# Edge lists of 128 rows, parts of 8, 10 and 7 groups, and two self products moved, in a graph layer with experts

**Profiler page.** The page is one execution under the profiler, slowest core; times in us unless marked ns, Lnnn a source line. Parts: engine busy times, 40 slices in busy tenths (PEclk is TensorE's granted clock), DMA queues, the critical chain, the costliest instruction groups (busy, mean ns, idle before and its releaser), DMA issues.

```text
span 1990.5 us, 37179 instructions
## 1 busy us (share of the span) xinstructions
PE 1724.4 (87%) x9369; PEld 1364.7 (69%) x9369; DVE 1357.9 (68%) x3962; ACT 1108.2 (56%) x3403; POOL 1332.2 (67%) x1106
## 2 busy tenths in 40 slices
PE   7789987999988889998898989899776789989994
PEld 5666655766666667776676666677455689878894
DVE  7766766777768767776787667767567846346666
ACT  4446654666556656655565655656544545545562
POOL 5088788788888888878888887878400716677531
PEclk9999986999989989998999989989798989999997
DMA  9889965778677767878777778766367725545466
GB/s 262 253 195 213 199 154 127 170 171 179 169 169 172 174 157 177 177 167 172 170 171 169 168 163 174 167 144 144 101 172 196 188 77 156 158 134 152 135 180 197
DMA packets 311613, 336.93 MB, mean 169 GB/s; under 512 B 132622, under 2 KB 259802, under 8 KB 311405
## 3 DMA queue, kind: packets, MB, share of 16 engines
q1 hardware_dynamic: 171862, 187.74, 38.2%
q0 software_dynamic: 130720, 138.83, 30.9%
q10 hardware_dynamic: 8823, 7.99, 1.3%
HBM read 253.32 MB, written 79.99 MB: 167 GB/s over the span
## 4 chain that ended last, share of the span: by engine, by line
PE 52%; DVE 13%; DMA 13%; POOL 9%; issue 7%; DVEq 2%; ACT 2%; SPq 2%; ACTq 1%; POOLq 0%
PE bank L835 50%; DMA wexp<-func_rows,a_src 7%; POOL wexp L771 6%; DVE acc L1985 4%; DMA g_all<-sorted_d 2%; POOL sorted_d L783 2%; DVEq L1985 1%; PE bank L1169 1%; DVE attr_s L1621 1%; DMA work<-mix_rows 1%; SPq L473 1%; SPq L469 1%; DMA rel_oh<-rel_d 1%; DVE work L1821 1%; PE bank L1002 1%
## 5 line engine op out<-in xcount | busy, mean ns | idle before, releaser
L771 POOL DMA_INDIRECT wexp<-func_rows,a_src x850 | 1063.7, 1251 | 316.8 <-issue 191.3
L1985 DVE SCALAR_TENSOR_TENSOR acc<-acc,corr,bank 125x257 f32 x850 | 403.3, 474 | 287.7 <-PE bank L835 237.1
L835 PE MATMUL bank<-wexp,onehot 125*125 125x257 f32 x1700 | 562.5, 428 | 20.4 <-DVE acc L1985 18.3
L835 PEld LDWEIGHTS bank<-wexp,onehot 125*125 125x125 f32 x1700 | 311.4, 202 | 101.0 <-ACT onehot L1363 32.0
L1355 ACT ACTIVATE onehot<-iota_r,a_rel 125x125 f32<-125x125 f32 x850 | 332.6, 391 | 71.3 <-PE bank L835 70.9
L1363 ACT ACTIVATE onehot<-onehot,a_p 125x125 f32<-125x125 f32 x850 | 330.8, 389 | 41.0 <-DVE a_p L1947 40.9
L783 POOL DMA_INDIRECT sorted_d<-acc,work x100 | 122.0, 1220 | 212.2 <-ACT acc L1425 122.1
L835 PE MATMUL bank<-g_all,wexp 128*128 128x128 f32 x1840 | 230.3, 279 | 8.3 <-issue 6.0
L835 PEld LDWEIGHTS bank<-g_all,wexp 128*128 128x128 f32 x1840 | 219.6, 195 | 10.3 <-issue 7.5
L835 PE MATMUL bank<-w_s,work 128*125 128x256 f32 x800 | 210.5, 385 | 4.3 <-ACT work L1346 3.4
L835 PE MATMUL bank<-work,w_s 128*128 128x250 f32 x800 | 212.1, 388 | 0.0
(11 more groups left out here) (305 smaller groups left out, 2575.0 us busy)
## 6 DMA issues: line engine op xcount, KB each, us to landing
rel_oh<-rel_d SPq DMA_DIRECT2D x50, 531.2 KB
attr_s<-in_attr SPq DMA_DIRECT2D x100, 224.0 KB
sorted_d<-spare SPq DMA_DIRECT2D x72, 257.0 KB, 7.5
work<-in_x SPq DMA_DIRECT2D x71, 224.0 KB
g_all<-sorted_d SPq DMA_DIRECT2D x115, 128.5 KB
work<-xnT_d SPq DMA_DIRECT2D x59, 250.0 KB
wexp<-func_rows,a_src POOLq DMA_INDIRECT x850
g_all<-y_d SPq DMA_DIRECT2D x32, 224.0 KB
```

Of the source, the lines that this page charges most:

```text
L771: pool.indirect_dma_start(ring[:, n % RING, :], None, func_rows, bass.IndirectOffsetOnAxis(ap=a_src[:, n // CS, n % CS:n % CS + 1], axis=0 ...
L835: return pe.matmul(o, l, r, start=first, stop=last_, **kw)
L1985: v.scalar_tensor_tensor(to, to, corr[:, k % 2, y:y + 1], bank[stepping[n % 3]][0:R, 0:D + 1], ALU.mult, ALU.add).then_inc(s("summed"), 1)
```

**Starting point.**

| | before |
|---|---|
| time, median of 3 runs (range) | 1999.99 us (1994.4 to 2000.56) |
| profiled execution's own time, and its span | 1992.28 us, 1990.5 us |
| granted TensorE clock, mean | 0.934 |
| busy PE, DVE, ACT, POOL | 87%, 68%, 56%, 67% |
| busy PE from 600 to 1000 us | 355.07 us of 400 |
| source-row gathers (L771), x850 | 1063.7 us, mean 1.251 us |
| step products (L835, 125x257), x1700 | 562.5 us, mean 0.428 us |
| sums (L1985), x850 | 403.3 us, mean 0.474 us |

**Computes.**

```python
xn = _layernorm(x, axis=-1)
# gnn: z = h @ W_func.T; e = leaky_relu([z[src], z[dst], w] @ W_att.T)
#      alpha = exp(e - max over the target) / sum over the target
#      agg = segment_sum(alpha * z[src], dst); h_new = h @ W_self.T + agg (h where no edge); h + relu(h_new)
# mix: linear attention with 8 heads, layernorm, 1024-wide feed-forward, layernorm
x = x + gnn(xn, edge_attr_64, node_vec1, src, dst) + mix(xn)
# ffn: router 256 -> 128 -> 6, best two of softmax, three 256x256 layers per expert
x = x + ffn(_layernorm(x, axis=-1))
```

**Change tried.** Lists have 128 edges, so that 784 lists (the last ones filled up with edges to a node that does not exist) need 833 steps instead of 850; the tables of lists become 119x7 instead of 85x10, and all tiles with an edge on a partition have 128 partitions. The three parts have 8, 10 and 7 groups instead of 9, 10 and 6, and the second part's routing begins three tiles sooner. The self products of groups 0 and 1 are issued on PE before the wait for the loop's last sum, into other banks.

```diff
-LISTS = E // R
-KEYS = 8
-STEPS = 850
-QS, CS = 85, 10
-JH = CS // 2
-LROW = CS * R
+LEN = 128
+LISTS = 784
+KEYS = 7
+STEPS = 833
+QS, CS = 119, 7
+JH = 4
+LROW = CS * LEN
...
-ZS = STEPS // GROUPS
+ZS = RUN
+STRAY = 10 ** 6
...
-ALL_PIECES = LISTS // CHUNK * PIECES
+CHUNKS = E // (R * CHUNK)
+ALL_PIECES = CHUNKS * PIECES
 FIRST = 4
-PIECE_AT = [None] * FIRST + [2 * p - 43 for p in range(FIRST, 8)] + [8 * p - 86 for p in range(8, ALL_PIECES)]
+PIECE_AT = [None] * FIRST + [2 * p - 43 for p in range(FIRST, 8)] + [39 * p // 5 - 85 for p in range(8, ALL_PIECES)]
...
-PACK = 9
+PACK = 5
...
-PARTS = (9, 10, 6)
-ROUTE0 = (None, 0, 11)
+PARTS = (8, 10, 7)
+ROUTE0 = (None, -3, 11)
...
+SELF_IN = (0, 6) + tuple(2 + 2 * (g % 2) for g in range(2, GROUPS))
...
-        iota_r = sb("iota_r", [R, R])
+        iota_r = sb("iota_r", [LEN, R])
...
-        ring = wexp[0:R, :].rearrange("p (t n) -> p t n", n=ROW)
+        ring = wexp[0:LEN, :].rearrange("p (t n) -> p t n", n=ROW)
...
-        rel_oh = sb("rel_oh", [128, RUN * R + 3], BF16, stack=place)
-        onehot = sb("onehot", [R, AHEAD, R], stack=place)
+        rel_oh = sb("rel_oh", [128, RUN * LEN], BF16, stack=place)
+        onehot = sb("onehot", [LEN, AHEAD, R], stack=place)
...
-                load("rel_in", rel_oh[:, 0:RUN * R], rel_d[RUN * k:RUN * (k + 1)].rearrange("t e -> (t e)")[None, :].to_broadcast([128, RUN * R]))
+                load("rel_in", rel_oh[:], rel_d[RUN * k:RUN * (k + 1)].rearrange("t e -> (t e)")[None, :].to_broadcast([128, RUN * LEN]))
...
-                    pool.indirect_dma_start(d_[:, c * R:(c + 1) * R], None,
-                                            s_.rearrange("(t e) -> t e", e=R), at).then_inc(s("sd_in"), 16)
+                    pool.indirect_dma_start(d_[:, c * LEN:(c + 1) * LEN], None,
+                                            s_.rearrange("(t e) -> t e", e=LEN), at).then_inc(s("sd_in"), 16)
...
-                    for b in blocks_of_part(2)[2 * z:2 * z + 2]:
+                    for b in blocks_of_part(2)[2 * PARTS[2] * z // BACK:2 * PARTS[2] * (z + 1) // BACK]:
...
-                    last = mm(k_look[:, PART * z:PART * (z + 1)], rel_oh[0:R, z * R:z * R + 128], s2_p[:, c * QS + q, :], True, True)
+                    last = mm(k_look[:, PART * z:PART * (z + 1)], rel_oh[0:R, z * LEN:(z + 1) * LEN], s2_p[:, c * QS + q, :], True, True)
...
-                        last = mm(pr_(2 + 2 * (g % 2))[:, j, :], c_xnT[k][:, c, j * R:(j + 1) * R], wself_s[:, c, :], c == 0, c == 1)
+                        last = mm(pr_(SELF_IN[g])[:, j, :], c_xnT[k][:, c, j * R:(j + 1) * R], wself_s[:, c, :], c == 0, c == 1)
...
+            pe.wait_ge(s("wself"), 2)
+            pe.wait_ge(s("m_z2"), GROUPS)
+            self_part(0)
+            self_part(1)
             pe.wait_ge(s("summed"), STEPS)
-            pe.wait_ge(s("wself"), 2)
             for i in range(GROUPS + 5):
-                if i < GROUPS:
+                if 2 <= i < GROUPS:
...
-            v.wait_ge(s("wexp_in"), 16 * LOADS_LATE)
-            for i in range(-3, ALL_TILES):
-                if i + 3 < ALL_TILES:
-                    stage(i + 3, 0, g_w1, "g_h1", "g_w1")
-                if 0 <= i + 2 < ALL_TILES:
-                    stage(i + 2, 1, g_w2, "g_h2", "g_w2")
-                if i < 0:
-                    continue
-                tile_rows(i)
-                if TILE0[1] <= i + 3 < ALL_TILES:
-                    row_numbers(i + 3)
-                for b in after_tile(i):
-                    combine(b)
-                if i == 22:
-                    number_rows(1, True)
-                if i == 40:
-                    number_rows(2, True)
+            def routed(i):
...
+            v.wait_ge(s("wexp_in"), 16 * LOADS_LATE)
+            for i in range(-3, ALL_TILES):
+                if i + 3 < ALL_TILES:
+                    stage(i + 3, 0, g_w1, "g_h1", "g_w1")
+                if 0 <= i + 2 < ALL_TILES:
+                    stage(i + 2, 1, g_w2, "g_h2", "g_w2")
+                if i < 0:
+                    routed(i)
+                    continue
+                tile_rows(i)
+                if TILE0[1] <= i + 3 < ALL_TILES:
+                    row_numbers(i + 3)
+                for b in after_tile(i):
+                    combine(b)
+                if i == 18:
+                    number_rows(1, True)
+                if i == 40:
+                    number_rows(2, True)
+                routed(i)
...
-        x=a["x"], src=a["src"], dst=a["dst"], attr=a["edge_attr_64"],
+        x=a["x"], src=c(np.concatenate([a["src"], np.zeros(LISTS * LEN - E, a["src"].dtype)])),
+        dst=c(np.concatenate([a["dst"], np.full(LISTS * LEN - E, STRAY, a["dst"].dtype)])), attr=a["edge_attr_64"],
...
```

More of the change, by code:

```diff
@@ L83 @@
 INDEX_AT, BLOCKS_AT = 17, 6
+HALF = (slice(0, JH * QS), slice(JH * QS, STEPS))
 PRODUCTS = [(kind, g, j) for i in range(1, GROUPS + 1) for kind, g, j in
@@ L153, in build @@
           bq, b1, bkv, rowvecs, rw1, rb1, rw2, rb2, ew1, ew2, ew3, eb1, eb2, eb3, b2col, out):
-    assert STEPS >= LISTS + BLOCKS - 1 and QS * CS == STEPS
+    assert LISTS * LEN >= E and STEPS >= -(-E // LEN) + BLOCKS - 1 and QS * CS == STEPS
     ctx = ExitStack()
@@ L171, in build @@
         func_rows = nc.dram_tensor("func_rows", (N, ROW), F32).ap()
-        ew_d = nc.dram_tensor("ew_d", (LISTS, R), F32).ap()
+        ew_d = nc.dram_tensor("ew_d", (LISTS, LEN), F32).ap()
         blk_d = nc.dram_tensor("blk_d", (STEPS,), I32).ap()
-        rel_d = nc.dram_tensor("rel_d", (STEPS, R), BF16).ap()
-        reset_d = nc.dram_tensor("reset_d", (STEPS, R), F32).ap()
+        rel_d = nc.dram_tensor("rel_d", (STEPS, LEN), BF16).ap()
+        reset_d = nc.dram_tensor("reset_d", (STEPS, LEN), F32).ap()
         pre_d = nc.dram_tensor("pre_d", (TABLES, 1 + STEPS), F32).ap()
@@ L213, in build @@
         sc = sb("sc", [R, BLOCKS])
-        blk_pk = sb("blk_pk", [1, GROUPS * PACK], I32)
+        blk_pk = sb("blk_pk", [1, RUNS * PACK], I32)
         acc = sb("acc", [R, BLOCKS * (D + 1)])
@@ L227, in build @@
         after_reset = after_lr + LROW + 4
-        spread = acc[0:BLOCKS, after_reset:after_reset + CS * QS // 2].bitcast(BF16)
-        after_spread = after_reset + CS * QS // 2 + 1
+        spread = acc[0:BLOCKS, after_reset:after_reset + (STEPS + 1) // 2].bitcast(BF16)[:, 0:STEPS]
+        after_spread = after_reset + (STEPS + 1) // 2 + 1
         s2_c = acc[0:BLOCKS, after_spread:after_spread + 2 * R].rearrange("p (k n) -> p k n", k=2)
@@ L340, in build @@
         blk_f = wexp[0:1, 3500:3500 + STEPS]
[L341 to L345, removed]
+        blk_s = wexp[0:1, 4360:4360 + RUNS * PACK]
+        assert FB * 2 * ROW <= 1600 and 4360 + RUNS * PACK <= RING * ROW
+        rowt = sb("rowt", [RUN, 2, LEN + 1])
+        ew_w = sb("ew_w", [WIN, 2, LEN])
         row_of, sel = sb("row_of", [WIN, 2, RUN]), sb("sel", [WIN, 2, RUN])
@@ L348, in build @@
         frel = sb("frel", [R, 2, RUN])
-        k_u = sb("k_u", [R, RUN])
-        k_e, k_f, k_b = sb("k_e", [RUN, R]), sb("k_f", [RUN, R]), sb("k_b", [RUN, R])
+        k_u = sb("k_u", [LEN, RUN])
+        k_e, k_f, k_b = sb("k_e", [RUN, LEN]), sb("k_f", [RUN, LEN]), sb("k_b", [RUN, LEN])
         k_m, k_rows, k_mi = sb("k_m", [1, 2, 1 + RUN]), sb("k_rows", [1, 3, RUN]), sb("k_mi", [RUN, 1])
-        k_cm, corr, a_p = sb("k_cm", [R, RUN]), sb("corr", [R, 2, RUN]), sb("a_p", [R, 2, RUN])
+        k_cm, corr, a_p = sb("k_cm", [R, RUN]), sb("corr", [R, 2, RUN]), sb("a_p", [LEN, 2, RUN])
         place = ExitStack()
@@ L360, in build @@
         ksbd = sb("ksbd", [128, 2, 128], stack=place)
-        a_src = sb("a_src", [R, QS, CS], I32, stack=place)
-        a_rel = sb("a_rel", [R, QS, CS], stack=place)
+        a_src = sb("a_src", [LEN, QS, CS], I32, stack=place)
+        a_rel = sb("a_rel", [LEN, QS, CS], stack=place)
         s2_p = sb("s2_p", [R, CS * QS, PART], BF16, stack=place)
-        rel_oh = sb("rel_oh", [128, RUN * R + 3], BF16, stack=place)
-        onehot = sb("onehot", [R, AHEAD, R], stack=place)
+        rel_oh = sb("rel_oh", [128, RUN * LEN], BF16, stack=place)
+        onehot = sb("onehot", [LEN, AHEAD, R], stack=place)
         place.close()
@@ L461, in build @@
         chain = bank[2]
-        k_look, k_far, k_moved = chain[:, 0:PART * RUN], chain[0:R, 64:64 + RUN], chain[0:R, 96:96 + RUN]
-        k_turn, k_ends, k_col = chain[0:RUN, 128:128 + R], chain[0:1, 256:256 + 2 * RUN], chain[0:RUN, 300:301]
+        k_look, k_far, k_moved = chain[:, 0:PART * RUN], chain[0:LEN, 64:64 + RUN], chain[0:R, 96:96 + RUN]
+        k_turn, k_ends, k_col = chain[0:RUN, 128:128 + LEN], chain[0:1, 256:256 + 2 * RUN], chain[0:RUN, 300:301]
         @block.sync
@@ L475, in _ @@
             with nc.allow_non_contiguous_dma(reason="one index of each pair of edge tiles"):
-                load("dlast_in", dlast[:], dst.rearrange("(p k e) -> p k e", k=KEYS, e=R)[:, :, R - 1:R]
```

(64 more changed lines are left out.)

6 lines of the change are left out of this document (3 added, 3 removed).

**After the run.** New time over old: 0.953, so faster.

The changed kernel took 1905.5 us (median of 4, 1897.6 to 1909.5) beside 1997.5 us of the kernel before on the same chip: a ratio of 0.953, 95% interval 0.950 to 0.957, so 4.7% faster. The forecast of 1935 us had the direction right and the gain too small: 65 us were forecast from 2000 us, and 92 measured. The measured time lies at the lower edge of the stated range, 1905 to 1985 us.

What follows compares the result with a forecast made beforehand. GpSimd's gathers were taken to pace the edge loop, with PE the limit after the change. Terms 45 + 8 + 14 + 6 - 5 = 68 us took 2000 to about 1932, stated as 1935 us, range 1905 to 1985.

Steps and rivals of the forecast that it cites:

- 45 us for waits: Edge loop: of VectorE's 54.5 us waiting for gathered runs between 300 and 1400 us, 45 us would be saved.
- 8 for the head: Head, before the steps: 51 gathers run back to back; issuing them faster would save 8 us.
- 14 for steps: End of the loop, behind the last mix group: the 17 steps dropped, at 0.84 us each, would save 14 us.
- 6 for self products and parts: Start of group pass: self products save 3.4 us; shorter first part starts tiles some 3 us sooner; together 6 us.
- 5 for the last part: Kernel's end: last part has 14 blocks for 12, so a fourth round of loads and sums costs 5 us.
- GpSimd sets the pace: Edge loop: GpSimd's 850 gathers, one every 1.56 us, never rest and set the pace, although PE is about 90% full.
- 128 rows are issued faster: Edge loop gathers: if they behave like writes (1.19 us with 125 rows, 0.99 with 128), the period could be 1.3 us.
- The rival: Gathers cost in proportion to rows, 1.24 us; with busier queues and the fourth round, 2008 us; chance of slower 0.03.
- a fuller PE would have a lower clock: Edge loop: PE's clock may suffer and its other waits stay, so 45 us were counted, not all of 54.5.
- A fuller PE seldom gives all back: Whole kernel: the reason for taking 1935 us instead of the summed forecast of about 1932 us.

**Why the prediction fell short.**

The main cause of the measured 92 us is the row count of the gathers: GpSimd issued a gather of 125 rows in 1.21 us (median; mean 1.25) and one of 128 rows in 0.95 us (mean 0.99), and in the kernel before it issued them one behind the other, with a gap of 0.3 us and no longer wait between 300 and 1400 us. With gathers of 128 rows put alone into the old kernel it took 1939.7 us instead of 1995.5. With gathers and products of 125 rows put back into the changed kernel, which leaves the last three edges of each list out, it took 1984.7 us instead of 1905.5.

The forecast added up 45 us for waits, 8 for the head, 14 for steps and 6 for self products and parts, less 5 for the last part: 68 us. What fell short is told term by term.

- **That GpSimd sets the pace though PE is nearly as full: right.** The period of 1.56 us that it read is the mean issue of 1.25 us and the gap of 0.3 us. A step of the loop took less, 1.51 us in the mean, because the sums began 79 us behind the first gather and ended 41 us behind the last one, the last 24 of them 0.84 us apart. With 833 steps and 125 rows the step was again 1.51 us.
- **That 128 rows are issued faster, read from a write of 128 rows that took 0.99 us beside one of 125 that took 1.19 us: right.** The gather came out at 0.95 us. The rival, a cost in proportion to the rows, would have given 1.24 us and is refuted.
- **The gain from the faster gather, 45 us for waits and 8 us for the head: near in sum, by luck.** The padded gathers alone gave 56 us. But the first sum did not come sooner (179.1 us before, 183.5 us with padded gathers, 181.4 us in the changed kernel), so nothing was won in the head; the loop itself got 55 us shorter, 10 more than the 45. The two errors cancel.
- **Nothing counted for products of 128 rows: this is the first step that failed.** The prediction had no term for them, and even feared that a fuller PE would have a lower clock. Padding the products of the old kernel from 125 to 128 rows, with weight zero in the last three, took another 17 us off (1939.7 to 1922.8 us). A product takes 380 ns in the middle either way; the granted clock in the loop rose from 0.94 to 0.96, that is, fewer stretches ran at 1.2 GHz and more at 2.4 GHz, while PE's waits added up to the same (104 and 107 us). Why the clock rose is open. "A fuller PE seldom gives all back" had the sign of the clock wrong: over the loop it went from 0.93 before to 0.97 after, with PE busy for 88% of it before and 92% after.
- **17 steps at 0.84 us, 14 us: the second step that failed.** They were priced at the pace of the last sums before the loop's end, behind the last mix group. With gathers and products of 128 rows in both, the loop of 833 steps took 23.5 us less than that of 850, and the step's time stayed 1.42 us, so the 17 steps were worth the mean pace (17 x 1.42 = 24 us). The run of sums 0.84 us apart at the loop's end shrank from 24 sums to 12. Counted that way, 12 steps out of the cheap end are 10 us and five at full price 7 us; the other 6 us were not taken apart, and the clock in the two loops differed too (0.96 and 0.97).
- **6 us from the self products and the shorter first part: not there.** From the start of the last sum to the first tile took 141.2 us before and 144.6 us after. The early self products won nothing, as the pass over the groups waits for its own loads: in the changed kernel's chain of waits SyncE issues them from 1364.3 us on, behind the last sum, and then come 7.5 us for rows of the mix result from 1372.2 us on and 10.7 us from 1403.0 us on. Its length in the kernels run here (139.9 to 145.6 us) goes with the granted clock in it (0.91 to 0.83), with and without the early self products; whether the clock is the cause was not tested.
- **Minus 5 us for the larger last part: too small, and for an incomplete reason.** The fourth round of loads came, but from the start of the last expert product to the end it cost only 2 us (27.9 to 30.2 us). The larger cost was not foreseen: the second part now begins at tile 37, but the last part's rows are numbered for the second time behind tile 40. GpSimd waited 12.8 us for that, could not scatter the second part's tiles, and PE stalled 15 us, where with the old parts it stalled 7 us. With parts and self products put back the kernel took 1893.3 us instead of 1905.5, and with the numbering moved ahead of tile 37 alone the stretch from the first tile to the end got 9.5 us shorter (399.3 to 389.8 us; 387.4 us with the old parts).

The account from the medians of the timed kernels: 56 us for the row count of the gather, 17 us for full products, 29.5 us for the lists (1922.8 to 1893.3 us), less 12 us for the new parts and self products. That is 90 us by construction, as each kernel starts from the one before it; the 2 us to 92 lie between two sets of runs of the kernel before. For the lists the profiled executions show only 21.6 us (1919.4 less 1897.8): 23.5 in the loop and 3.4 ahead of it, less 5.3 behind it. The other 8 us of the 29.5 lie within the spread between runs of these kernels.

The Trainium skill, "DMA: Bandwidth & Descriptors", section "Why a DMA increments its semaphore by 16 and not by 1", says that a transfer is spread over the largest number of engines, 16 at most, that divides the slowest dimension of both its sides, some direct copies issued by GpSimd excepted. By that rule 128 and 112 rows go to all 16 and 125 rows to 5. The traces agree in how they group the row counts: 112 and 128 rows took 0.93 and 0.95 us to issue with the same number of packets, 125 rows took 1.21 us with 80 packets more for each gather. No run here shows which engines were used, nor that the spread is why the issue is slower. The Trainium skill, "TensorE: Matmul & The Clock Gate", Part 1, says that the clock is held at half by default and that activity releases it. Here the granted clock in the loop was 0.94 with products of 125 rows and 0.96 with products of 128, at the same waits of PE.

**What to carry to other kernels.**

Before a loop of indirect DMAs is called bound by PE, compare the mean issue time plus gap with the mean period of the gathers (here 1.25 + 0.3 against 1.56 us), and look at GpSimd's longest wait; if it never waits longer than the gap, GpSimd paces the loop, even at 80% busy, and the row count is the first thing to look at. The counts that were cheap here are 112 and 128, both multiples of 16; padding with rows that nothing reads is enough (56 us here for a memset and a wider tile). If PE has low-clock stretches, try products of all 128 rows as well (17 us here); the padding is free in the product's own time. And when the borders of a staged schedule are moved, move every step number that was tied to them.

**What the runs showed of the hardware.**

- The issue of a gather by GpSimd took 0.95 us for 128 rows of 1032 bytes, 0.93 us for 112, and 1.21 us for 125 (medians); writes of 125 rows took 1.19 us beside it in every kernel. The shortest gap to the next was 0.3 us.
- Nor did the row count set the issue time in proportion for short rows: a gather of 85 rows of 500 bytes took 1.10 us (kernel before), one of 119 rows of 512 bytes 1.11 us (the change).
- A gather of 125 rows made about 127 packets on GpSimd's queue, one of 112 or 128 rows about 48 (500 to 1100 us: 49419 packets for 388 gathers of 125 rows, 19465 for 407 of 112, 19626 for 410 of 128).
- A matmul with 257 columns of float32 took 380 ns in the middle for 125, 128 and 112 rows, and up to 795 ns at half clock. The mean of all followed the clock: 423 ns with 125 rows, 415 with 128 in the same kernel, 418 with 112 and 412 with 128 in the changed one, where the clock in the loop was 0.94, 0.96, 0.95 and 0.97.
